# Class-key products with 64 moving columns, embedding products over 128 rows

## The chip, the cores and the metric

The kernel runs on one core of a Trainium2 chip. The metric is the device time of one execution in microseconds (us); lower is better. Three timed runs of the kernel before gave 2530.29, 2538.53 and 2542.85 us. The trace that is read here comes from one further, profiled execution of 2538.92 us, whose span from first to last instruction is 2537.2 us. TensorE's granted clock is given as a share of 2.4 GHz; the profile shows two levels, 1.00 (2.4 GHz) and 0.50 (1.2 GHz), and means of them over longer stretches.

## The reference

The model embeds 8 images of 1024 tokens with 29 features, puts a class token in front, and applies an attention layer, then a second attention and a mixture of 64 experts.

```python
emb = jnp.einsum('bsf,fd->bsd', x, W)            # f = 29, d = 128
h = concatenate([cls_tok, emb + pe])             # (8, 1025, 128)
h = h + attn(layernorm(h))                       # 8 heads of 16, with biases
h = h + ffn(layernorm(h))
# in ffn: layernorm, second attention, residual, layernorm, softmax router, top 2 of 64 experts,
# capacity per expert, gelu between two matmuls, weighted sum of both experts, residual
```

## The kernel before

One program issues the work of five engines by hand, with semaphores. The stages are a prologue, an attention part, and the experts. The attention part, from about 100 to 1970 us, has 16 slots, one for each batch and each of the two attentions: n = 4 pair + k, with k = 0 to 3. A slot has 8 heads x 8 chunks of 128 tokens = 64 steps. In each step TensorE multiplies for the row maxima of a head three further on (L569, 2 matmuls of 64 rows and 512 columns), for the scores (L596, likewise) and for the values (L606, 8 passes of 256 columns). VectorE reduces the maxima products over 1024 keys (L1090), ScalarE takes the exponential (L1011). Two buffers of PSUM hold maxima products, three banks are shared in turn by the scores and everything else.

Between these steps lies the other work, at places that the table STEP (for k = 3 and 0) and the table EARLY (for k = 1 and 2) fix by hand. TensorE, VectorE and ScalarE walk through the same order. A slot prepares the next one: the embeddings e0 and e1 (only at k = 3 and 0, steps 14 and 15), transposes of the normalised tokens, the projections q0, k0, q1, k1, the class token's products, the values v0 and v1 (L658, steps 48 and 50). A slot also finishes the one before: the transposes of the context, and the output projections o0 and o1 (L701, steps 6 and 7).

Two pieces of this are touched by the change:

- **The embedding**, in `prepare` of TensorE at L629. Each of e0 and e1 has four products of xT (the tokens, transposed, 29 partitions) with tokw (29 partitions). An fp32 product is two passes in the trace, so e0 has 8 and e1 has 8. VectorE adds the positions at L1161 into hb, which e1 waits for when the bank is wanted again, and at k = 0 VectorE itself waits there until the batch two before has left hb. SP loads xT for each batch (L415).
- **The class-key products** `ck`, L652 and L654, at step 34 for k = 1 and 2 and step 38 for k = 3 and 0. The class token's key is held as one column for each head in bdp, in a high and a low part: 16 columns. For each of 8 chunks, the high part of q is multiplied by these 16 columns, and then the low part of q, in the same 16 columns of PSUM: 16 matmuls, each of which loads its own 128 x 128 weights from qh or ql. The type is a rounded fp32 (F32R) with one pass. VectorE adds the two parts at L1182.

At the transposes of row maxima (L586, one for each head, in step 8h + 1) a slot can be measured in octets of steps. In the prologue TensorE also runs matmuls on ones that nothing reads (`warm`, L558), in counts from the table WARM; none of these stand in the attention part. VectorE's memsets and the constant loads of SP open the program; the load of xT follows SP's wait for the semaphore "clear".

Of the kernel before, what the change touches and what calls it, by code (L numbers as in the profile page):

```python
# [7 lines left out]
ALU = mybir.AluOpType  # L8
ACT = mybir.ActivationFunctionType
AX_X = mybir.AxisListType.X  # L10
# [6 lines left out]
P = 128  # L17
D = 128
H = 8
C = D // H  # L20
B = 8
S = 1024
NC = S // P
NT = NC + 1
F_IN = 29
# [11 lines left out]
def later(n):  # L37
# [4 lines left out]
HALF = 64  # L42
GRP = 3 * C
LAG = 2
WARM = {"start": 40, "e0": 2, "e1": 40, "nt0": 2, "nt1": 2, "q0": 4, "k0": 4, "q1": 4, "k1": 4, "ntc": 1, "qc": 4,
        "vc": 1, "v0": 2, "v1": 2, "cq0": 2, "cq1": 18, "pt": 1, "co": 1}
CLS_ROWS = 16
# [140 lines left out]
def build(nc, x, cls_tok, pe, tokW, wq1, wk1, wv1, bq1, bk1, bv1, wo1, bo1,  # L188
# [3 lines left out]
    with ctx:  # L192
        def sb(name, shape, dt=F32):
            return ctx.enter_context(nc.sbuf_tensor(name, shape, dt))
# [19 lines left out]
        iota1 = sb("iota1", [P, E])  # L214
        valid = sb("valid", [P, NT])
        pe_t = sb("pe_t", [P, NC, D])
        tokw = sb("tokw", [F_IN, D])
        wq = sb("wq", [P, 2, D])
        wk = sb("wk", [P, 2, D])
        wv = sb("wv", [P, 2, D])  # L220
# [15 lines left out]
        zero = sb("zero", [P, SC * ROW])  # L236


        xT = sb("xT", [F_IN, S])
        hb = sb("hb", [P, 2, NT, D])  # L240
        G = sb("G", [P, 2, NT, D])
        N = sb("N", [P, NT, D])
# [147 lines left out]
        @block.sync  # L390
        def _(sp):
            loads = [(ident[:, :], ident_d), (headmask[:, :], headmask_d), (headmaskT[:, :], headmaskT_d),
                     (iota1[:, :], iota_d), (valid[:, :], valid_d), (pe_t[:, :, :], pe), (tokw[:, :], tokW),
                     (wq[:, 0, :], wq1), (wk[:, 0, :], wk1), (wv[:, 0, :], wv1), (wo[:, 0, :], wo1),
                     (wq[:, 1, :], wq2), (wk[:, 1, :], wk2), (wv[:, 1, :], wv2), (wo[:, 1, :], wo2),
                     (bq[:, :], bq1), (bk[:, :], bk1), (bv[:, :], bv1),
                     (bo[:, :], bo1.broadcast_to([P, D])), (g1[:, :], ln1g), (c1[:, :], ln1b),
                     (g2[:, :], ln2g.broadcast_to([P, D])), (c2[:, :], ln2b.broadcast_to([P, D])),
                     (wrt[:, :], wr), (lower[:, :], lower_d), (b1t[:, :, :], b1), (token[:, :], token_d)]
            assert len(loads) == CONSTS  # L400
            for dst, src in loads:
                sp.dma_start(dst, src).then_inc(s["const"], 16)
            sp.wait_ge(s["clear"], 1)
            sp.dma_start(clst[0:1, :], cls_tok).then_inc(s["cls"], 16)
            sp.dma_start(xT[:, :], x[:, 0:S]).then_inc(s["x"], 16)
            sp.wait_ge(s["init"], 3)
            for h in range(H):

# [2 lines left out]

            def load_tokens(b):

                sp.dma_start(xT[:, :], x[:, bass.ds(b * S, S)]).then_inc(s["x"], 16)

            def stack(p, z=None):

# [117 lines left out]
        def _(pe_):  # L535
# [81 lines left out]
            def prepare(z, name):  # L617
# [28 lines left out]
                                    start=True, stop=True)  # L646
                elif name == "ck":
                    pe_.wait_ge(s["bd"], j + 1)
                    for c in range(NC):
                        o = psX[:, 2 * c * H:2 * (c + 1) * H]  # L650
                        cs = slice(c * P, (c + 1) * P)
                        pe_.matmul(o, qh[:, cs], bdp[:, 1, :, :].rearrange("p i h -> p (i h)"), start=True,  # L652
                                   stop=False)
                        mm = pe_.matmul(o, ql[:, cs], bdp[:, 1, :, :].rearrange("p i h -> p (i h)"), start=False,  # L654
                                        stop=True)
                elif name in ("v0", "v1"):
                    for c in range(4):
# [408 lines left out]
        def _(dve):  # L1066
            dve.sem_inc(s["p1u"], TAKEN_0)
            dve.memset(zero[:, :], 0.0)
            dve.memset(clst[:, :], 0.0).then_inc(s["clear"], 1)
            dve.memset(ones_bf[:, :], 1.0)  # L1070
            dve.memset(ones_f[:, :], 1.0)
# [58 lines left out]
            def prepare(z, name, link):  # L1130
# [42 lines left out]
                elif name in ("q0", "q1", "k0", "k1"):  # L1173

                    i = int(name[1])
                    cs = slice(512 * i, 512 * i + 512)
                    hi, lo, bias = (qh, ql, bq) if name[0] == "q" else (kh, kl, bk)
                    dve.wait_ge(s["hi"], 4 * j + (1 if name[0] == "q" else 2) + 2 * i)
                    dve.scalar_tensor_tensor(lo[:, cs], psX[:, :], bias[:, 0:1] if a == 0 else 0.0,
                                             hi[:, cs].bitcast(F32), ALU.add, ALU.subtract).then_inc(s["xfree"], 1)  # L1180
                elif name == "ck":
                    dve.tensor_reduce(mxu[:, w, :, :, 1], psX[:, 0:2 * NC * H].rearrange(  # L1182
                        "p (c i h) -> p h c i", i=2, h=H), AX_X, ALU.add).then_inc(s["xfree"], 1)
                elif name == "cc":
                    dve.tensor_copy(csc[:, 0:1], x.heads[:, 0:1]).then_inc(s["xfree"], 1)
                elif name == "pt":
                    dve.tensor_copy(pcT[:, :, 0:H], x.hc.rearrange("p (h c) -> p c h", c=NC)).then_inc(s["xfree"], 1)
                    link(dve.tensor_tensor(csc[:, 6:7], csc[:, 3:4], csc[:, 4:5], ALU.add))
                    dve.scalar_tensor_tensor(cmv[:, :], vcb[0:H, w, :], csc[:, 4:5], headmaskT[0:H, :], ALU.mult,
                                             ALU.mult)  # L1190
                    link(dve.reciprocal(csc[:, 7:8], csc[:, 6:7]))
                    for q in range(4):
                        dve.tensor_copy(crd[32 * q:32 * q + H, :], csc[:, 7:8])
                elif name == "co":
                    dve.tensor_tensor(cm[:, :], psX[:, 0:D], headmaskT[:, :], ALU.mult).then_inc(s["xfree"], 1)
                    dve.sem_inc(s["cmk"], 1)
# [599 lines left out]
```

## Time and profile before

| what | value |
|---|---|
| timed runs, median | 2538.53 us (2530.29 to 2542.85) |
| profiled execution, span | 2538.92 us, 2537.2 us |
| mean granted clock of TensorE | 0.944 |
| TensorE matmul busy | 2329.8 us, 92% |
| VectorE busy | 1903.5 us, 75% |
| ScalarE busy | 1574.9 us, 62% |
| embedding matmuls (L629) | 128, 21.9 us busy |
| class-key matmuls (L652, L654) | 128 and 128, 29.5 and 29.3 us busy |

Matmuls overlap one another, so TensorE's busy time isn't time at its peak; the distance between the starts of neighbouring matmuls tells more than the length of one. The windows view gives, for a stretch between two times, how long each engine was busy and the mean granted clock. The same steps in different slots can be laid side by side in it.

### The profile page before, as it was taken

How to read it: one execution, taken by the hardware profiler on the slowest of the kernel's cores; microseconds unless marked ns; L12 is line 12 of the kernel's file. 1: busy time of each engine (PE TensorE's matmuls, PEld its weight loads, DVE VectorE, ACT ScalarE, POOL GpSimd, SP SyncE). 2: the span in 40 equal slices, each digit the busy share in tenths (PEclk: the TensorE clock that was granted, in tenths of full speed). 3: DMA queues.
4: the chain of work that ended last, by engine and by line, in shares of the span. 5: the costliest groups of instructions: out<-in, count | busy, mean ns of one | idle time of the engine just before them, and what ended most of it. 6: DMA issues, size and time to landing. Idle time of an engine off the chain costs nothing. (4 is left out here: it accounts for less than half of the span.)

```text
span 2537.2 us, 58022 instructions
## 1 busy us (share of the span) xinstructions
PE 2329.8 (92%) x18253; PEld 1286.1 (51%) x18253; DVE 1903.5 (75%) x3602; ACT 1574.9 (62%) x3212; POOL 826.9 (33%) x1142
## 2 busy tenths in 40 slices
PE   7899999998899999998999999989999499999992
PEld 3334444443444444443444444434444299999992
DVE  2778788887878887877888888878895355656655
ACT  1277777776677777676787767767777043443430
POOL 4032020425230212525010325230122545565652
PEclk8699999999999999898999999999999799999996
DMA  5332213131312112121202131212111244443446
GB/s 168 68 103 71 52 24 53 34 56 36 55 31 44 39 39 48 40 47 30 52 19 52 32 57 30 52 22 40 29 24 29 69 122 125 125 135 122 139 129 229
DMA packets 116550, 169.32 MB, mean 67 GB/s; under 512 B 32231, under 2 KB 68203, under 8 KB 116288
## 3 DMA queue, kind: packets, MB, share of 16 engines
q1 hardware_dynamic: 95488, 130.37, 22.5%
q0 software_dynamic: 20800, 35.67, 4.3%
q8 instruction: 139, 2.28, 0.4%
q14 instruction: 123, 1.01, 0.1%
HBM read 70.61 MB, written 60.04 MB: 51 GB/s over the span
## 5 line engine op out<-in xcount | busy, mean ns | idle before, releaser
L1090 DVE TENSOR_REDUCE mxu<-ps 128x1 f32<-128x1024 f32 x1024 | 1237.9, 1218 | 192.3 <-PE ps L569 182.8
L1011 ACT ACTIVATE pr<-ps 128x512 f32<-128x512 f32 x2048 | 1108.1, 594 | 354.5 <-PE ps L596 330.6
L596 PE MATMUL ps<-qst,kst 64*128 64x512 f32 x2048 | 802.8, 469 | 21.0 <-ACT pr L1011 16.9
L569 PE MATMUL ps<-kst,qst 64*128 64x512 f32 x2048 | 791.2, 467 | 25.5 <-DVE mxu L1090 20.1
L606 PE MATMUL psV<-pr,vt 128*32 128x256 f32 x8192 | 677.2, 403 | 0.1
L569 PEld LDWEIGHTS ps<-kst,qst 64*128 64x128 f32 x2048 | 321.9, 194 | 331.7 <-DVE mxu L1090 155.4
L596 PEld LDWEIGHTS ps<-qst,kst 64*128 64x128 f32 x2048 | 332.5, 191 | 49.6 <-ACT pr L1011 31.2
L606 PEld LDWEIGHTS psV<-pr,vt 128*32 128x32 f32 x8192 | 163.8, 109 | 361.0 <-issue 261.9
L1620 POOL TENSOR_TENSOR Ut<-vcb,Ut 128x128 f32<-128x128 f32 x128 | 52.9, 417 | 844.5 <-ACT Ut L909 829.0
L1724 POOL DMA_INDIRECT shares<-hb,oidx x256 | 257.3, 1005 | 83.9 <-issue 83.6
L882 PE MATMUL ps<-ctxT,pr 128*128 128x128 f32 x2048 | 240.0, 276 | 0.3 <-DMA ctxT<-in_w 0.2
L882 PEld LDWEIGHTS ps<-ctxT,pr 128*128 128x128 f32 x2048 | 235.8, 192 | 3.2 <-DMA ctxT<-in_w 1.0
L1061 ACT ACT_TABLE_LOAD x32 | 41.1, 1283 | 299.0 <-PE ps L874 299.0
L1464 DVE CAST kh<-ps 128x512 fp32r<-128x512 f32 x64 | 44.0, 688 | 199.5 <-PE ps L864 199.3
L1061 ACT ACTIVATE pr<-ps,b1t 128x512 f32<-128x512 f32 x256 | 155.5, 696 | 0.7
L1651 POOL DMA_INDIRECT slots_in<-x2w,sidx x126 | 123.7, 982 | 40.0 <-issue 40.0
L872 PE MATMUL ps<-kh,qh 128*128 128x512 f32 x256 | 116.1, 454 | 6.5 <-DVE ql L1470 5.1
L873 PE MATMUL ps<-kh,ql 128*128 128x512 f32 x256 | 102.6, 401 | 0.0
L874 PE MATMUL ps<-kl,qh 128*128 128x512 f32 x256 | 102.3, 399 | 0.0
L872 PEld LDWEIGHTS ps<-kh,qh 128*128 128x128 f32 x256 | 79.6, 311 | 16.6 <-ACT pr L1061 16.0
L1627 POOL TENSOR_TENSOR ohs<-oh 128x576 bf16<-128x576 f32 x7 | 9.9, 1415 | 218.7 <-DVE oh L1245 218.7
L873 PEld LDWEIGHTS ps<-kh,ql 128*128 128x128 f32 x256 | 80.9, 316 | 0.2
(315 smaller groups left out, 2622.2 us busy)
## 6 DMA issues: line engine op xcount, KB each, us to landing
slots_in<-zero POOLq DMA_DIRECT2D x64, 264.0 KB, 3.9
N<-slots_in SPq DMA_DIRECT2D x64, 264.0 KB, 2.7
qst<-qh SPq DMA_DIRECT2D x256, 64.0 KB
kst<-kh SPq DMA_DIRECT2D x256, 64.0 KB
nT<-in_w SPq DMA_DIRECT2D x64, 256.0 KB, 2.9
ctxT<-in_w SPq DMA_DIRECT2D x64, 256.0 KB, 3.6
shares<-zero POOLq DMA_DIRECT2D x36, 256.0 KB, 2.4
qst<-ql SPq DMA_DIRECT2D x128, 64.0 KB
```

The lines of the kernel that those rows point to most:

```text
L569: pe_.matmul(ps[:, BANKS + 2 * (t % 2) + i, :], qst[half, h // 2, c * P:(c + 1) * P], kst[half, h // 2, 512 * i:512 * i + 512], start=True ...
L596: pe_.matmul(ps[:, z.bank((t, i)), :], kst[half, h // 2, c * P:(c + 1) * P], qst[half, h // 2, 512 * i:512 * i + 512], start=True, stop=Tr ...
L606: mm = pe_.matmul(psV[32 * j:32 * j + 32, 0:256], vt[:, w, c, h, :], pr[:, t % 4, 256 * j:256 * j + 256], start=(c == 0), stop=(c == NC - 1))
L872: pe_.matmul(ps[:, f, :], w1h[i][:, f:F:FC], xh[i], start=True, stop=False)
L873: pe_.matmul(ps[:, f, :], w1l[i][:, f:F:FC], xh[i], start=False, stop=False)
L874: pe_.matmul(ps[:, f, :], w1h[i][:, f:F:FC], xl[i], start=False, stop=True).then_inc(s["hp"], 1)
L882: mm = pe_.matmul(ps[:, 4 + i, c * P:(c + 1) * P], hid[i][:, f, c * P:(c + 1) * P], w2t[i][:, f, :], start=(f == 0), stop=(f == FC - 1))
L1011: act.activation(pr[:, t % 4, 512 * i:512 * i + 512], ps[:, z.bank((t, i)), :], ACT.Exp, scale=SCALE).then_inc(s["exp"], 1)
L1061: act.activation(hid[i][:, f, :], ps[:, f, :], ACT.Gelu_apprx_tanh, bias=b1t[:, f, bass.ds(e, 1)]).then_inc(s["gl"], 1)
L1090: dve.tensor_reduce(mxu[:, w, h, c, 0:1], ps[:, first:first + 2, :].rearrange("p b s -> p (b s)"), AX_X, ALU.max).then_inc(s["p1u"], 1)
L1651: pool.indirect_dma_start(out=slots_in, out_offset=bass.IndirectOffsetOnAxis(ap=sidx[rows_of, c, k:k + 1], axis=0), in_=rows[rows_of, c, : ...
L1724: pool.indirect_dma_start(out=shares, out_offset=bass.IndirectOffsetOnAxis(ap=oidx[:, i, c:c + 1], axis=0), in_=yout[i][:, c, :], in_offse ...
```

## The change

The class-key's 16 columns are read four times over with a stride of zero, so that the moving operand has 64 columns. The eight chunks then fill the whole PSUM bank, 512 columns in place of 128, and VectorE reads the first 16 columns of each 64. tokw and xT get 128 partitions. VectorE clears both at the start, SP's loads write the first 29 partitions, and tokw's load moves behind the wait for "clear" since it has to follow the memset. The embedding's matmuls then use 128 rows of the array, 99 of them with zeros.

```diff
+CK_COLS = 64
-        tokw = sb("tokw", [F_IN, D])
+        tokw = sb("tokw", [P, D])
-        xT = sb("xT", [F_IN, S])
+        xT = sb("xT", [P, S])
@@ SP, start
-                     (iota1[:, :], iota_d), (valid[:, :], valid_d), (pe_t[:, :, :], pe), (tokw[:, :], tokW),
+                     (iota1[:, :], iota_d), (valid[:, :], valid_d), (pe_t[:, :, :], pe),
-            assert len(loads) == CONSTS
+            assert len(loads) == CONSTS - 1
             sp.wait_ge(s["clear"], 1)
+            sp.dma_start(tokw[0:F_IN, :], tokW).then_inc(s["const"], 16)
             sp.dma_start(clst[0:1, :], cls_tok).then_inc(s["cls"], 16)
-            sp.dma_start(xT[:, :], x[:, 0:S]).then_inc(s["x"], 16)
+            sp.dma_start(xT[0:F_IN, :], x[:, 0:S]).then_inc(s["x"], 16)
@@ SP, load_tokens
-                sp.dma_start(xT[:, :], x[:, bass.ds(b * S, S)]).then_inc(s["x"], 16)
+                sp.dma_start(xT[0:F_IN, :], x[:, bass.ds(b * S, S)]).then_inc(s["x"], 16)
@@ TensorE, ck
                     pe_.wait_ge(s["bd"], j + 1)
+                    keys = bdp[:, 1, :, :].rearrange("p i h -> p (i h)").unsqueeze(1).broadcast_to(
+                        [P, CK_COLS // (2 * H), 2 * H])
                     for c in range(NC):
-                        o = psX[:, 2 * c * H:2 * (c + 1) * H]
+                        o = psX[:, CK_COLS * c:CK_COLS * (c + 1)]
                         cs = slice(c * P, (c + 1) * P)
-                        pe_.matmul(o, qh[:, cs], bdp[:, 1, :, :].rearrange("p i h -> p (i h)"), start=True,
+                        pe_.matmul(o, qh[:, cs], keys, start=True,
                                    stop=False)
-                        mm = pe_.matmul(o, ql[:, cs], bdp[:, 1, :, :].rearrange("p i h -> p (i h)"), start=False,
+                        mm = pe_.matmul(o, ql[:, cs], keys, start=False,
                                         stop=True)
@@ VectorE, start
             dve.memset(zero[:, :], 0.0)
+            dve.memset(tokw[:, :], 0.0)
+            dve.memset(xT[:, :], 0.0)
             dve.memset(clst[:, :], 0.0).then_inc(s["clear"], 1)
@@ VectorE, ck
-                    dve.tensor_reduce(mxu[:, w, :, :, 1], psX[:, 0:2 * NC * H].rearrange(
-                        "p (c i h) -> p h c i", i=2, h=H), AX_X, ALU.add).then_inc(s["xfree"], 1)
+                    dve.tensor_reduce(mxu[:, w, :, :, 1], psX.rearrange(
+                        "p (c r i h) -> p r h c i", c=NC, i=2, h=H)[:, 0], AX_X, ALU.add).then_inc(s["xfree"], 1)
```

## Rows read from the trace of the kernel before

**Rows 1.** The page: busy time by engine, and the granted clock in 40 slices.
```profile
PE 2329.8 (92%) x18253; PEld 1286.1 (51%) x18253; DVE 1903.5 (75%) x3602; ACT 1574.9 (62%) x3212; POOL 826.9 (33%) x1142
...
PEclk8699999999999999898999999999999799999996
```

**Rows 2.** The page, costliest groups: one of VectorE.
```profile
L1090 DVE TENSOR_REDUCE mxu<-ps 128x1 f32<-128x1024 f32 x1024 | 1237.9, 1218 | 192.3 <-PE ps L569 182.8
```

**Rows 3.** Windows view: stretch length, busy (count) by engine, PEclk, DMA. Around class-key groups.
```profile
1344.63:1357.37 12.74, 12.74 (x121) 6.32 (x117) 10.94 (x18) 9.14 (x21) 0.99 (x2) 1.00 0.60 102
387.60:401.50 13.90, 13.90 (x121) 6.69 (x117) 10.95 (x18) 9.13 (x21) 0.99 (x2) 0.88 0.60 107
1813.43:1827.23 13.80, 13.80 (x121) 6.65 (x117) 10.81 (x18) 9.13 (x20) 0.42 (x1) 0.88 0.51 87
864.64:879.98 15.34, 15.34 (x122) 7.07 (x118) 11.10 (x18) 9.14 (x21) 0.99 (x2) 0.78 0.56 98
1457.25:1471.30 14.05, 14.05 (x127) 7.40 (x127) 11.82 (x22) 9.39 (x21) 0.99 (x2) 1.00 0.61 104
1108.82:1124.03 15.21, 15.21 (x127) 7.70 (x127) 11.82 (x22) 9.39 (x21) 0.99 (x2) 0.89 0.59 98
981.12:996.63 15.51, 15.49 (x127) 8.12 (x127) 11.83 (x22) 9.46 (x21) 0.99 (x2) 0.89 0.61 103
```

**Rows 4.** Windows view, same columns: before and after falls of the clock.
```profile
388.00:391.40 3.40, 3.40 (x32) 2.59 (x30) 2.29 (x3) 1.53 (x5) 0.00 (x0) 1.00 0.51 88
391.40:394.80 3.40, 3.40 (x22) 1.14 (x22) 1.58 (x4) 1.55 (x4) 0.99 (x2) 0.50 0.33 68
1067.20:1070.70 3.50, 2.23 (x20) 1.26 (x20) 1.96 (x4) 1.43 (x3) 3.34 (x5) 0.99 0.00 0
1070.70:1077.50 6.80, 6.24 (x32) 3.18 (x32) 5.15 (x10) 2.17 (x4) 3.96 (x3) 0.50 0.29 89
586.00:589.40 3.40, 0.80 (x10) 0.16 (x8) 0.00 (x0) 1.08 (x2) 3.32 (x2) 1.00 0.00 0
```

**Rows 5.** Windows view, same columns: two octets of steps with an embedding in them.
```profile
454.37:482.73 28.36, 26.47 (x222) 11.25 (x219) 26.75 (x47) 21.12 (x47) 14.19 (x25) 0.94 0.08 23
...
932.80:962.51 29.71, 27.92 (x222) 11.75 (x219) 26.95 (x47) 21.12 (x47) 14.19 (x25) 0.89 0.07 22
...
1059.65:1090.21 30.56, 27.78 (x222) 12.26 (x219) 26.18 (x47) 21.13 (x47) 16.50 (x29) 0.89 0.08 23
```

**Rows 6.** Windows view, same columns: value groups (192.80, 1836.90), an output projection.
```profile
192.80:202.50 9.70, 9.70 (x86) 4.88 (x82) 6.50 (x9) 7.23 (x17) 2.55 (x5) 1.00 0.59 115
1836.90:1846.60 9.70, 9.70 (x86) 4.85 (x82) 6.49 (x9) 7.23 (x17) 0.42 (x1) 1.00 0.49 82
340.00:348.20 8.20, 7.93 (x73) 4.40 (x69) 7.34 (x17) 5.05 (x11) 0.00 (x0) 1.00 0.01 3
```

**Rows 7.** Groups of TensorE by shape: busy us, mean ns of one, idle before.
```profile
L658 PE MATMUL ps<-wv,nT 128*128 128x128 f32 x256 | 38.7, 296 | 0.0
...
L652 PE MATMUL ps<-bdp,qh 128*128 128x16 f32 x128 | 29.5, 259 | 0.5 <-DVE bdp L1171 0.5
...
L629 PE MATMUL ps<-tokw,xT 29*128 29x128 f32 x128 | 21.9, 319 | 13.8 <-DVE hb L1161 11.7 <-DMA xT<-in_x 2.1
...
L666 PE MATMUL ps<-kh,bdp 128*8 128x512 f32 x32 | 12.7, 398 | 3.7 <-DVE Ux L1108 3.2 <-ACT vt L963 0.3 <-ACT pc L969 0.2
```

**Rows 8.** Timeline: start us, us, engine, line, operation, shapes, count, idle before.
```profile
1.14 0.50 DVE L1068 MEMSET zero<- 128x528 f32 x1 [1.14 <-PEq L1786]
...
13.81 0.25 SPq L405 DMA_DIRECT2D xT<-in_x  x1
...
20.37 1.12 PE L629 MATMUL ps<-tokw,xT 29*128 29x128 f32 x8 [2.05 <-DMA xT<-in_x]
...
1346.18 0.28 PE L652 MATMUL ps<-bdp,qh 128*128 128x16 f32 x1
...
1347.88 0.26 PE L654 MATMUL ps<-bdp,ql 128*128 128x16 f32 x1
```

## The prediction

> **What bounds the kernel now.** I read the page first. TensorE is the busiest engine [rows 1], but a busy share alone doesn't make it the limit, so the costliest groups came next: the row reduction of the maxima products, L1090, is VectorE's largest item, and nearly all of its idle time (182.8 of 192.3 us) ends when the matmul of L569 ends [rows 2]. The steps of one attention slot go round between TensorE and VectorE with two buffers of maxima, so a stretch in which TensorE is slow is lost and isn't made up. That leads to TensorE's clock. The PEclk row [rows 1] has slices at 0.8 and at 0.7 among the others of the attention part. That is a mean over 63 us each, so it can hide short stretches at a much lower clock.
>
> I then asked the windows view where these stretches are. It shows the following pattern. Around the class-key group at 389 us, the granted clock is 1.00 (2.4 GHz) up to 391.4 and 0.50 (1.2 GHz) right after it, while TensorE is busy for the whole 3.40 us on both sides [rows 4]. So the engine hadn't been idle. What it had been doing was 16 class-key matmuls whose moving operand has 16 columns. Twice the loss of the mean clock times the length of a row of [rows 3] is the time at half clock in it: 2 x 0.12 x 13.90 = 3.3 us for a short fall, 2 x 0.22 x 15.34 = 6.7 for a long one. Of the 15 class-key groups of the attention part twelve are followed by a fall, nine by a short one and three by a long one (the third of these in the first slot). After the two embedding groups (29 rows of the array in use) of the seven batches embedded inside the attention part, the clock falls in five cases, and in a sixth, at 589, it falls after a stretch in which TensorE was busy for only 0.80 of 3.40 us [rows 4]. After the 15 pairs of value groups (L658, 128 rows and 128 columns) and the 15 pairs of output projections (L701, likewise) it never falls: all those windows stand at 1.00 [rows 6]. Embedding and value matmuls have the same number of columns and the same place between score matmuls, and differ in rows. So both few columns and few rows go with a fall.
>
> **What a fall costs.** This can be read by comparing the same eight steps of a slot, from one transpose of the row maxima (L586) to the next, with the class-key group in between [rows 3]. In the middle slots of a pair (k = 1, 2) these take 12.74 us with no fall, 13.90 with a short one (four such cases, from 13.80 to 13.90) and 15.34 with a long one. In the other slots they take 14.05 us with no fall and 15.21 to 15.51 with a short one (five cases). VectorE's busy time is the same in each kind (10.94, 10.95, 11.10), so nothing else is in the difference. A short fall costs about 1.2 us and a long one 2.6. There are direct controls for what the kernel does without the fall, so nothing has to be guessed of what comes late next.
>
> **The change, part by part.**
>
> Class-key products (L652, L654): 64 columns where there were 16. In time, the sixteen of a group start within 1.70 us, 15 distances of 0.113 us, with 16 columns each [rows 8], and each matmul loads its own 128-column weights. The nearest row for more columns of this type is L666 with 512, whose matmuls have a mean of 398 ns beside 259 for L652 [rows 7]. By the slope between the two, (398 - 259) / 496 = 0.28 ns a column, 48 columns are 13 ns. Bounds: 0 to 13 ns for 256 matmuls, 0 to 3.4 us. I take 0: what sets the pitch now doesn't look like the 16 columns, since 16 at L666's 398 ns for 512 would be 12 ns of the 110. The weight load, which every one of them has and whose size stays, is the likely one. A gain in their own time is excluded, as there is as much to load and more to stream. In clock, all twelve falls away give 9 x 1.2 + 3 x 2.6 = 18.6 us. VectorE's reduction at L1182 reads 128 values in both kernels.
>
> Embedding products (L629): tokw and xT get 128 partitions, 99 of which hold zeros. A pass with 128 rows isn't longer than one with 29: L658, 128 rows by 128 columns, has a mean of 296 ns, L629 with 29 rows 319 [rows 7]; cost 0, and the ends are 0 on both sides, as the columns stay 128. In clock: over two octets of steps, a batch with a short fall takes 28.36 us, one with a long fall 29.71 [rows 5], so a short one again costs some 1.3 and the undisturbed time would be about 27.1. The first kind occurs twice, the second once: 2 x 1.2 + 2.6 = 5.0 us. Two further batches (slots k = 0) have a long fall each, 30.56 us in [rows 5], but there TensorE waits for VectorE between the two embedding groups (busy 2.23 of 3.50 us before the fall [rows 4]), and filling rows doesn't fill a wait. I count them at half, 1 x 2.6, with 0 to 5.2 as bounds. The batch at 589 stays.
>
> Prologue: two more memsets on VectorE before the semaphore "clear". The nearest row is 0.50 us for 528 columns [rows 8], so 128 + 1024 columns are about 1.1 us. The queue of SP reaches the load of xT only at 13.81 us, behind the 27 constant loads [rows 8], and VectorE's memset of the 528 columns ended at 1.64, so the later "clear" makes no one wait there. tokw's load moves from the 7th to the 27th place of that queue and is still ahead of xT's, whose landing ends TensorE's wait at 20.37 [rows 8]. The other memsets and the warm-up shift by 1.1 us in front of the same wait. Cost 0, and at most 1.1 us if this cover is gone. The prologue's own class-key and embedding groups are followed by falls too, but among waits and warm-up matmuls; I count 0, bound 3 us gained.
>
> Sum against the profiled execution's 2538.92 us (span 2537.2; the median of the three timed runs is 2538.53, so both scales agree within 0.4): 18.6 + 5.0 + 2.6 = 26.2 us off, 2512.7, say **2513**.
>
> **A rule against it.** The class-key rows show a fall with TensorE busy throughout [rows 4]. The Trainium skill, "TensorE: Matmul & The Clock Gate", section "HAM oscillation — how this bites in real kernels", has the clock return to half after idle gaps of the engine, and its remedy is to close gaps; by that reading alone, padding a group that has no gap changes nothing, and the time would be 2539. The trace speaks against taking it so narrowly, since busy 3.40 of 3.40 us was followed by 0.50. The same page, in the note on the peak-current limiter in "Seeing it yourself", says that another throttle doesn't trip on all-zero operands, since it is driven by current; were the clock's measure of that kind, the 99 zero rows would count for nothing and only the class-key part would pay: 2538.9 - 18.6 = 2520.
>
> **Rivals.**
> A. *Only the columns count* (the zero rows draw nothing). For it: nothing in this trace has zero rows of that number to look at. Against: embedding and value groups differ by rows alone. 2538.9 - 18.6 = 2520. Chance 0.15.
> B. *Only the rows count*, and the class-key group has its falls for another reason than its few columns. For it: the group's matmuls use all 128 rows, and its pitch, the time for each weight load, stays. Against: value groups load the same weights at 128 columns and have no fall [rows 6]. 2538.9 - 5.0 - 2.6 = 2531. Chance 0.08.
> C. *The change doesn't do what it says*: neither padding moves the clock, or the falls come a little later instead, at the next thin group (the class context, L677 to L682) or wait. For it: 0.80 of 3.40 us busy was followed by a fall as well [rows 4], so waits have their own falls, and they stay. Against: where a class-key group had no fall, none came soon after either, 12.74 and 14.05 us at 1.00 [rows 3]. 2539. Chance 0.13.
> D. *Slower*: streaming the wider operand takes the place of the weight load as what sets the pitch, and the class-key falls stay. The place is the 240 class-key matmuls inside the attention part. Were 64 columns of a narrow matmul four times as dear each as those of L666, they would take 4 x 398 x 64 / 512 = 199 ns [rows 7], 86 more than the pitch of 113: 240 x 0.086 = 21 us. With the embedding's gain alone that is 2538.9 + 21 - 7.6 = 2552. From 32 ns a matmul on it is slower than before if the columns gain nothing (7.6 us / 240), from 109 ns on if all falls go (26.2 / 240). The slope of 0.28 ns a column speaks against it. Chance 0.07.
> The forecast itself, with all or nearly all twelve falls gone, has 0.57, and its own range is 2500 to 2524: down for the half-counted batches, the prologue and luck with the falls that aren't touched, up for two or three class-key falls that stay, 3.4 us of columns and the 1.1 of the prologue.
>
> **How the numbers follow.** Other falls, at the class context and at TensorE's waits, remain, and where they land shifts with everything before them; they are worth 1.2 to 2.6 each, and two more or fewer are 5 us. The range that should hold the time 8 times in 10 goes from 2499 to 2537: it takes in A and B and leaves out D, half of C and a little below. Half a per cent, about what a measurement of this kernel can tell from no change, is 12.7 us, so "faster" is below 2525.8: nearly all of the forecast, nearly all of A, little of B: 0.54 + 0.13 + 0.02 = 0.69. "Same": the rest of these, most of B and C: 0.23. "Slower": D and a little of C, 0.08.
>
> **What would show it.** In the changed kernel's windows, the stretches from transpose to transpose around the class-key groups should be 12.7 us (k = 1, 2) and 14.1 (k = 3, 0) in at least ten of the twelve cases, at 1.00; the pitch of L652 and L654 should stay at 0.11 us; the two octets around an embedding should be near 27.1 us at 1.00 for k = 3. The mean clock of the core should rise. If the class-key stretches keep 13.9 and 15.3 at 0.88, B or C holds; if the embedding's keep 0.94, A. The prediction is wrong as a whole if the falls go and the stretches don't get shorter, or if as many falls appear elsewhere.

## The result, and the profile after

Over seven runs the changed kernel takes 2520.86 us in the median (2516.59 to 2523.05), the kernel before 2531.04 (2530.29 to 2542.85). The ratio is 0.994, with a 95% interval of 0.9923 to 0.9956: faster by 0.6%. The two medians themselves are 10.2 us apart (0.4%), and the forecast of 2513 is missed by 8 us. The profiled execution took 2520.86 us with a span of 2519.1, so its span is 18.1 us below that of the one profiled before; 26.2 had been forecast. Four more runs of the kernel before brought its median from 2538.53 down to 2531.04. The trace that the prediction rests on belongs to one of the longer executions.

The page of the changed kernel, the lines that answer to [rows 1, 2]:

```profile
PE 2304.4 (91%) x18253; PEld 1280.0 (51%) x18253; DVE 1901.4 (75%) x3604; ACT 1574.6 (63%) x3212; POOL 825.8 (33%) x1142
...
PEclk8699999999999999998999999999999799999996
...
L1096 DVE TENSOR_REDUCE mxu<-ps 128x1 f32<-128x1024 f32 x1024 | 1238.1, 1218 | 168.0 <-PE ps L571 158.9
```

TensorE is busy for 25 us less with the same number of matmuls, and VectorE's wait for the maxima products fell from 182.8 to 158.9 us. The mean granted clock rose from 0.944 to 0.957.

The windows view of the changed kernel, with the columns of [rows 3]: length, busy time of PE, PEld, DVE, ACT and POOL, granted clock, DMA. These are the same eight steps around a class-key group, for k = 1 (278.56) and k = 2 (856.96), for k = 3 (498.00, 968.89), and for the first slot:

```profile
278.56:291.31 12.75, 12.75 (x121) 6.32 (x117) 10.95 (x18) 9.14 (x21) 0.98 (x2) 1.00 0.61 112
...
498.00:512.07 14.07, 14.07 (x127) 7.39 (x127) 11.70 (x22) 9.30 (x21) 0.99 (x2) 1.00 0.61 103
...
856.96:869.71 12.75, 12.75 (x121) 6.32 (x117) 10.94 (x18) 9.13 (x21) 0.99 (x2) 1.00 0.61 107
968.89:983.02 14.13, 14.13 (x127) 7.47 (x127) 11.79 (x22) 9.40 (x21) 0.99 (x2) 1.00 0.62 103
...
167.71:183.50 15.79, 13.93 (x123) 6.75 (x123) 12.36 (x22) 9.47 (x21) 2.53 (x5) 0.95 0.68 141
```

All fourteen stretches behind the first slot stand at 1.00. What took 13.90 and 15.34 us in [rows 3] takes 12.75, and what took 15.21 to 15.51 takes 14.07 to 14.14. These are the times of the undisturbed stretches of the kernel before, to a hundredth or a tenth. In the first slot a short fall is left, and it comes where TensorE had been waiting.

The same view over two octets of steps with an embedding in them, at k = 3 (451.60, 922.59) and at k = 0 (572.49, 1043.45), to be read against [rows 5]:

```profile
451.60:479.31 27.71, 25.40 (x223) 11.33 (x219) 26.56 (x47) 20.98 (x47) 14.16 (x25) 1.00 0.07 23
922.59:950.28 27.69, 25.38 (x222) 11.33 (x219) 26.56 (x47) 20.96 (x47) 14.16 (x25) 1.00 0.07 23
...
572.49:605.34 32.85, 27.16 (x222) 12.38 (x219) 25.50 (x47) 20.96 (x47) 18.70 (x31) 0.90 0.10 30
1043.45:1076.15 32.70, 27.36 (x222) 12.50 (x219) 25.58 (x47) 20.99 (x47) 18.48 (x31) 0.90 0.08 24
```

At k = 3 the falls are gone. At k = 0 they aren't, and the stretch that took 30.56 us before [rows 5] now takes 32.70. How this is to be read is said below, with the chain on GpSimd.

The timeline of the changed kernel around one class-key group (first and last matmul), and the groups of TensorE by shape (busy us, mean ns):

```profile
858.51 0.30 PE L656 MATMUL ps<-bdp,qh 128*128 128x64 f32 x1
...
860.20 0.28 PE L658 MATMUL ps<-bdp,ql 128*128 128x64 f32 x1
```

```profile
L656 PE MATMUL ps<-bdp,qh 128*128 128x64 f32 x128 | 29.8, 279 | 0.6 <-DVE bdp L1177 0.6
...
L631 PE MATMUL ps<-tokw,xT 128*128 128x128 f32 x128 | 22.2, 326 | 19.0 <-DVE hb L1167 16.2 <-DMA xT<-in_x 2.7
```

Sixteen matmuls start within 1.69 us where it was 1.70 [rows 8]. Each is 20 ns longer (279 against 259 [rows 7]) and none starts later for it.

**Where the 18.1 us are.** Sums of differences between the two traces, the same steps side by side: the fifteen class-key stretches gave 17.2 us, the three pairs of octets at k = 3 gave 3.4 (28.36, 29.71 and 28.42 against 27.7), the three at k = 0 took 3.2 more (34.09, 30.56 and 30.48 against 32.85, 32.70 and 32.73), and the rest of the sixteen slots gave 2.8; that makes 20.2 from the first score matmul to the last slot's end. The prologue is 1.45 us longer and the part behind the attention 0.65.

### The profile page after: what moved, and what is told of

The parts are those of the page before. It is cut to its first block and busy times, and to the rows that moved or that the text cites. A ratio compares the mean times of both kernels' runs of the same rounds, so it can differ in the third digit from the quotient of the medians.

```text
span 2519.1 us, 58024 instructions
## 1 busy us (share of the span) xinstructions
PE 2304.4 (91%) x18253; PEld 1280.0 (51%) x18253; DVE 1901.4 (75%) x3604; ACT 1574.6 (63%) x3212; POOL 825.8 (33%) x1142
## 5 line engine op out<-in xcount | busy, mean ns | idle before, releaser
L1096 DVE TENSOR_REDUCE mxu<-ps 128x1 f32<-128x1024 f32 x1024 | 1238.1, 1218 | 168.0 <-PE ps L571 158.9
L598 PE MATMUL ps<-qst,kst 64*128 64x512 f32 x2048 | 790.7, 462 | 20.0 <-ACT pr L1015 16.0
L571 PE MATMUL ps<-kst,qst 64*128 64x512 f32 x2048 | 776.0, 459 | 26.8 <-DVE mxu L1096 21.3
L608 PE MATMUL psV<-pr,vt 128*32 128x256 f32 x8192 | 665.3, 397 | 0.1
L571 PEld LDWEIGHTS ps<-kst,qst 64*128 64x128 f32 x2048 | 316.3, 191 | 328.3 <-DVE mxu L1096 159.0
L876 PEld LDWEIGHTS ps<-kh,qh 128*128 128x128 f32 x256 | 79.5, 311 | 16.8 <-ACT pr L1065 16.2
L878 PEld LDWEIGHTS ps<-kl,qh 128*128 128x128 f32 x256 | 79.7, 311 | 0.3
```

What stands on the lines that cost most here:

```text
L571: pe_.matmul(ps[:, BANKS + 2 * (t % 2) + i, :], qst[half, h // 2, c * P:(c + 1) * P], kst[half, h // 2, 512 * i:512 * i + 512], start=True ...
L598: pe_.matmul(ps[:, z.bank((t, i)), :], kst[half, h // 2, c * P:(c + 1) * P], qst[half, h // 2, 512 * i:512 * i + 512], start=True, stop=Tr ...
L608: mm = pe_.matmul(psV[32 * j:32 * j + 32, 0:256], vt[:, w, c, h, :], pr[:, t % 4, 256 * j:256 * j + 256], start=(c == 0), stop=(c == NC - 1))
L876: pe_.matmul(ps[:, f, :], w1h[i][:, f:F:FC], xh[i], start=True, stop=False)
L878: pe_.matmul(ps[:, f, :], w1h[i][:, f:F:FC], xl[i], start=False, stop=True).then_inc(s["hp"], 1)
L1096: dve.tensor_reduce(mxu[:, w, h, c, 0:1], ps[:, first:first + 2, :].rearrange("p b s -> p (b s)"), AX_X, ALU.max).then_inc(s["p1u"], 1)
```

## The experiments

### The change's two halves, and a second trace of each kernel

The changed kernel was run once more, and beside it each half of the change alone.

> The changed kernel once more, so that its parts can be read against it on one chip. Theory (the clock falls after thin matmuls, the paddings take these falls away, and what they free between a batch's scatter and the second embedding group at k = 0 is lost in GpSimd's chain of 32.3 to 32.7 us): ratio to the kernel before about 0.995, class-key stretches 12.75 us (k = 1, 2) and 14.1 (k = 3, 0), no fall after a class-key group. Rival (the falls moved by chance of where they lie in time): some of the twelve stretches at 13.9 or 15.3 again.

Measured: 2522.02 us (2518.76 to 2523.49, 6 runs) against 2536.34 for the kernel before (23 runs), ratio 0.9933 (0.9911 to 0.9955). The fourteen class-key stretches are 12.60 to 12.75 and 14.07 to 14.16 us at 1.00 again, and the three pairs at k = 3 take 27.73. So the class-key stretches and the pairs at k = 3 repeat well. The pairs at k = 0 don't: 29.60, 30.75 and 32.70 us where the first trace had 32.85, 32.70 and 32.73.

The class-key's half alone has 64 columns and the embedding as it was. Against the changed kernel, without the lines of the loads and memsets:

```diff
-        tokw = sb("tokw", [P, D])
+        tokw = sb("tokw", [F_IN, D])
-        xT = sb("xT", [P, S])
+        xT = sb("xT", [F_IN, S])
```

> 64 columns in the class-key products, embedding as before (29 rows). Theory (columns and rows act each on their own group): all class-key stretches at 12.75 and 14.1 us with clock 1.00, the three pairs of octets with an embedding at k = 3 still 28.4 to 29.7 us; some 10 to 13 us of the change's gain, ratio about 0.996. Rival (only a common effect of both paddings): falls after class-key groups stay in several slots, ratio 0.999.

Measured: 2528.02 us (9 runs), ratio 0.9956 (0.9939 to 0.9972). The windows view of this kernel, two class-key stretches and two pairs of octets with an embedding at k = 3:

```profile
856.48:869.23 12.75, 12.75 (x121) 6.32 (x117) 10.95 (x18) 9.14 (x21) 0.99 (x2) 1.00 0.59 112
922.11:951.82 29.71, 27.91 (x223) 11.85 (x219) 26.85 (x47) 21.12 (x47) 14.19 (x25) 0.89 0.07 22
450.29:478.67 28.38, 26.48 (x222) 11.24 (x219) 26.80 (x47) 21.12 (x47) 14.18 (x25) 0.94 0.07 23
```

All fourteen class-key stretches are undisturbed, and all three embeddings at k = 3 have their falls, of the same 28.4 and 29.7 us as in [rows 5]. The gain is 8.3 us between medians, somewhat less than the 10 to 13 expected.

The embedding's half alone has 128 rows and the class-key products as they were. Against the changed kernel, without the end of the class-key's loop and VectorE's reduction:

```diff
+                    keys = bdp[:, 1, :, :].rearrange("p i h -> p (i h)")
-                        o = psX[:, CK_COLS * c:CK_COLS * (c + 1)]
+                        o = psX[:, 2 * c * H:2 * (c + 1) * H]
```

> 128 rows with 99 zeros in the embedding, class-key products with 16 columns as before. Theory (rows count, also where they hold zeros): the pairs of octets with an embedding at k = 3 take 27.7 us at clock 1.00, the class-key stretches mostly 13.9 and 15.3 as in the kernel before; ratio about 0.998. Rival (zero rows draw nothing, and the embedding's falls went only because everything before them moved): 28.4 to 29.7 us again in at least two of the three.

Measured: 2528.2 us (12 runs), ratio 0.9965 (0.995 to 0.9981), 8.1 us below the kernel before, where a ratio of 0.998 was expected. The same view:

```profile
384.25:398.17 13.92, 13.92 (x121) 6.56 (x117) 10.95 (x18) 9.13 (x21) 0.99 (x2) 0.88 0.59 104
858.22:873.55 15.33, 15.33 (x122) 7.07 (x118) 11.09 (x18) 9.12 (x20) 0.99 (x2) 0.78 0.55 98
926.39:954.09 27.70, 25.40 (x222) 11.34 (x219) 26.57 (x47) 20.95 (x47) 14.15 (x25) 1.00 0.08 23
```

It is the mirror image: eleven of the fifteen class-key groups are followed by a fall, and the three embeddings at k = 3 are clean at 27.70 us. So columns and rows act each on their own group, and rows act although 99 of the 128 hold zeros. Of the 8.1 us between medians the three pairs show only 2 to 3.4 (by either trace of the kernel before); where the rest lies stays open.

The Trainium skill, in "TensorE: Matmul & The Clock Gate", section "Seeing it yourself", has all-zero operands leave the peak-current limiter alone. The clock's falls here don't follow such a measure, since 99 rows of zeros beside the 29 of data were enough to keep the clock up.

The rows aren't the whole condition. At k = 3 TensorE waits 0.95 us for VectorE between e0 and e1. Timeline of the kernel before and of the changed kernel, and the windows view of the kernel before over the pair in the first slot:

```profile
1420.94 1.12 PE L629 MATMUL ps<-tokw,xT 29*128 29x128 f32 x8 [0.95 <-DVE hb L1161]
...
462.31 1.13 PE L631 MATMUL ps<-tokw,xT 128*128 128x128 f32 x8 [0.94 <-DVE hb L1167]
...
122.10:148.11 26.01, 24.96 (x222) 11.11 (x219) 24.04 (x39) 20.76 (x46) 3.88 (x12) 1.00 0.01 2
```

With the wait and 29 rows the clock fell (TensorE was busy for 72% of the 3.4 us ahead); with the same wait and 128 rows it didn't; and in the first slot, with 29 rows and no wait, it didn't either, in none of the four traces with 29 rows. So it looks as if few rows and a wait were both needed; the first slot differs in more than the wait, and no run changes the wait alone.

### A smaller dose

Against the changed kernel, without VectorE's reduction, which follows the columns:

```diff
-CK_COLS = 64
+CK_COLS = 32
-                        mm = pe_.matmul(x4[:, c, :], xT[:, (4 * i + c) * P:(4 * i + c + 1) * P], tokw[:, :],
+                        mm = pe_.matmul(x4[:, c, :], xT[0:HALF, (4 * i + c) * P:(4 * i + c + 1) * P], tokw[0:HALF, :],
```

> Both paddings at a lower dose: the class-key products with 32 columns, the embedding over 64 rows. Theory (the amount of work that passes through the array decides, not that a padding is there): some falls after class-key groups and embeddings come back, a third to two thirds of the twelve and of the three; ratio 0.996 to 0.999. Rival (any padding is enough): the same stretches and the same ratio as the changed kernel, 12.75, 14.1 and 27.7 us.

Measured: 2527.26 us (2521.19 to 2531.6, 9 runs), ratio 0.9955 (0.9938 to 0.9971). A third to two thirds of the falls were expected back. Windows view, three class-key stretches, and a pair of octets with an embedding:

```profile
383.58:397.48 13.90, 13.90 (x121) 6.57 (x118) 10.96 (x18) 9.14 (x21) 0.99 (x2) 0.88 0.63 108
749.11:763.05 13.94, 13.94 (x121) 6.68 (x117) 10.95 (x18) 9.13 (x21) 0.99 (x2) 0.88 0.58 107
857.75:871.63 13.88, 13.88 (x122) 6.60 (x118) 10.95 (x18) 9.14 (x21) 0.99 (x2) 0.88 0.60 109
924.50:952.16 27.66, 25.12 (x222) 11.29 (x219) 26.51 (x47) 20.97 (x47) 14.19 (x25) 1.00 0.07 23
```

With 32 columns falls come back after four of the fourteen class-key groups behind the first slot (three shown, the fourth 15.24 us), all of them short. With 64 rows none comes back at the embeddings at k = 3. The dose matters for the columns, as the theory had it; for the rows half was already enough, against what it expected. The rival that any padding does it is out for the columns.

### The kernel before once more

> The kernel before once more, for a second trace of it. Theory (the padded kernels' gain is that of falls after thin matmuls, and how many there are depends on where the groups lie in time): 8 to 13 of the 15 class-key stretches at 13.8 us or more, and a span of 2529 to 2540 us. Rival (the first trace, at 2537.2 us, was a kernel with unusually many falls): 5 or fewer such stretches in a run some 8 us shorter.

Measured: one run of 2533.09 us, span 2531.4. Windows view, three class-key stretches and an embedding at k = 3:

```profile
385.10:398.96 13.86, 13.86 (x121) 6.59 (x118) 10.94 (x18) 9.13 (x21) 0.99 (x2) 0.88 0.58 103
626.28:640.34 14.06, 14.06 (x127) 7.40 (x127) 11.81 (x22) 9.39 (x21) 0.99 (x2) 1.00 0.59 100
1447.84:1463.15 15.31, 15.31 (x126) 7.67 (x127) 11.81 (x22) 9.40 (x21) 0.98 (x2) 0.89 0.60 101
451.79:480.11 28.32, 26.43 (x223) 11.40 (x219) 26.76 (x47) 21.20 (x47) 14.15 (x25) 0.94 0.08 23
```

Nine of the fifteen groups have a fall here, as the theory expected, and none of the fourteen behind the first slot a long one; in the trace of the prediction it was twelve, three of them long. Behind the first slot that is 8 x 1.2 = 9.6 us here against 9 x 1.2 + 2 x 2.6 = 16.0 there, and the spans differ by 5.8. So the number of falls in one and the same kernel varies between two executions, and with it the time by several us. The rival's five or fewer isn't what the trace has, but its point, that the first trace had many falls, holds in part.

### The chain on GpSimd that hides TensorE's time at k = 0

Before the second embedding group at k = 0 TensorE waits for VectorE, which waits for GpSimd. Timeline of the changed kernel, the start of the batch's scatter, the two embedding groups and VectorE's wait between them (start, us, engine, line, idle before):

```profile
554.26 0.19 POOL L1653 TENSOR_TENSOR tick<-tick 128x1 f32<-128x1 f32 x1 [7.73 <-issue]
...
579.88 1.16 PE L631 MATMUL ps<-tokw,xT 128*128 128x128 f32 x8
...
585.96 0.23 DVE L1166 COPY hb<-clst 128x128 f32<-128x128 f32 x1 [4.86 <-POOL G L1561]
...
586.93 2.04 PE L631 MATMUL ps<-tokw,xT 128*128 128x128 f32 x8 [4.66 <-DVE hb L1167]
```

From the first to the last line it is 32.67 us. In the trace before it is 32.73, and over the three such slots of the two traces of either full kernel and of the two half changes it lies between 32.29 and 32.73, whatever the clock does in between (up to 32.81 in the other two kernels that keep this order and all 18 scatters). GpSimd issues 18 scatters, 1.29 us apart, and then normalises the batch.

So the length of the pair at k = 0 by itself misleads: it depends on how much of these 32.3 to 32.7 us lies ahead of the pair. Windows view of the second trace of the kernel before, two pairs, and of the changed kernel, two pairs:

```profile
574.43:607.63 33.20, 27.50 (x222) 12.51 (x219) 25.59 (x47) 21.00 (x47) 18.69 (x31) 0.90 0.09 29
1048.87:1081.84 32.97, 27.50 (x222) 12.31 (x219) 25.53 (x47) 21.10 (x47) 18.60 (x31) 0.90 0.08 24
...
575.22:604.82 29.60, 25.65 (x223) 11.49 (x219) 26.90 (x47) 20.98 (x47) 16.79 (x29) 1.00 0.09 28
1043.96:1074.71 30.75, 26.71 (x223) 11.95 (x219) 27.15 (x47) 20.96 (x47) 17.50 (x29) 0.94 0.08 24
```

Here the three pairs of the changed kernel are 6.0 us shorter in all, in the first two traces they were 3.2 longer. Counted from the scatter's start to the end of the pair, the slots take 52.31, 51.39 and 51.22 us in the trace before and 51.08, 50.94 and 50.97 after: 1.9 us less, and 2.1 less in the second traces.

To take this cover away, both kernels were run with 10 of the 18 scatters in the first six batches. This leaves out the tokens of chunks 5 to 8 of these batches, which then don't reach the experts; it is an experiment and no version to be used. The line that shortens them:

```diff
-                        scatter(2 * z.pair if z.k == 3 else 2 * z.pair - 1)
+                        scatter(2 * z.pair if z.k == 3 else 2 * z.pair - 1, some=range(5), short=True)
```

> The kernel before, with 10 of the 18 scatters of each of the first six batches (chunks 0 to 4 only; the tokens of chunks 5 to 8 of these batches don't reach the experts). Theory (GpSimd's chain, tick to second embedding group 32.3 us, sets the end of that stretch at k = 0): the chain is 8 x 1.29 = 10.3 us shorter, TensorE's wait ahead of the second embedding group at k = 0 (2 to 5 us) goes, and so does ScalarE's 3.2 us wait for GpSimd at k = 1; three of each make some 20 to 25 us less than before, ratio near 0.991. Rival (the wait is for VectorE's own work): no gain, ratio 1.000.

> The changed kernel with the same 10 of 18 scatters. Theory (what the paddings free in the stretches that GpSimd sets was lost there): against the other short kernel it gains more than the changed kernel gains over the one before, 18 to 25 us in place of 14. Rival (nothing was hidden, the falls were only priced too high): 14 us or less.

Measured: 2505.25 us (2499.4 to 2506.43, 4 runs), ratio 0.9878 (0.986 to 0.9896), and 2485.96 us (2483.87 to 2491.62, 5 runs), ratio 0.9819 (0.9803 to 0.9836). The windows view over the pair of octets with an embedding at k = 0, of the kernel before with fewer scatters:

```profile
573.32:601.69 28.37, 26.46 (x222) 11.24 (x219) 26.70 (x47) 21.12 (x47) 14.19 (x25) 0.94 0.07 22
1039.73:1067.96 28.23, 26.44 (x222) 11.24 (x219) 26.67 (x47) 21.13 (x47) 14.20 (x25) 0.94 0.07 22
```

and of the changed kernel with fewer scatters:

```profile
570.53:598.26 27.73, 25.40 (x223) 11.34 (x219) 26.56 (x47) 20.98 (x47) 14.20 (x25) 1.00 0.07 23
1031.23:1058.97 27.74, 25.41 (x222) 11.34 (x219) 26.59 (x47) 20.97 (x47) 14.20 (x25) 1.00 0.08 23
```

Without the long chain the stretches at k = 0 look like those at k = 3: 28.2 to 28.4 us with a fall, 27.73 without, and both paddings work in them. TensorE's wait of 4.7 us is 0.9 us. The eight scatters less bring the kernel before down by 29.6 us, where 20 to 25 were expected. Fewer scatters also move less data, so not all of this need be the chain. The short kernel before also has the one exception at the rows: its first pair at k = 3, with 29 rows and the wait of 0.94 us, took 27.71 us at 1.00. The other five pairs behind its first slot have their falls. Whether the whole change is worth more in the short kernels, the times don't settle: 19.3 us between the medians, against 14.3 for the full kernels, but the two ratios to the kernel before divide to 0.994, as for the full ones. What is shown is the stretch: fixed at 32.3 to 32.7 us with the chain, free to follow the clock without it.

### Two attempts to start later

TensorE comes too early to the second embedding group, so I moved the group, its statistics and the first projections at k = 0, and then also the normalised tokens at k = 1, where ScalarE waits 3.2 us for GpSimd. Both versions start from the changed kernel.

```diff
+LATE = {
+    "e0": 16, "e1": 18, "stat1a": 19, "stat1b": 20, "stat1c": 21,
+    "n1": 24, "n2": 24, "n3": 24, "n4": 24, "n5": 25, "n6": 25, "n7": 26, "n8": 26, "n0": 27,
+    "nt0": 25, "nt1": 28, "q0": 29, "k0": 30, "q1": 32, "k1": 33,
+}
+    if k == 0:
+        return LATE.get(name, STEP[name])
```

> The changed kernel with the embedding, its statistics, and the first projections one to three steps later at k = 0 alone. Theory (GpSimd's chain of 32.3 us sets when the second group may start, and TensorE stands still for 4.7 us since it comes too early in its order): the wait shrinks to under 1.5 us and no fall follows the embedding at k = 0; 3 x 2 to 3 x 5 us less than the changed kernel, so a ratio to before of 0.988 to 0.991. Rival (what comes after waits as long instead, at the projections): same as the changed kernel, 0.993.

Measured: 2532.69 us (11 runs), ratio 0.9993 (0.998 to 1.0005), so 11 us above the changed kernel. TensorE's waits of this kernel between 550 and 690 us (us in total, times, longest):

```profile
PE ps L646 <- ACT mT L928: 3.7, 1, 3.7
PE ps L580 <- DVE mxu L1105: 2.1, 5, 0.7
PE ps L597 <- DVE hb L1176: 2.0, 1, 2.0
```

The wait went from 4.7 to 2.0 us as intended, and another of 3.7 us took its place at the transposes of the tokens, as the rival had it. The first slot, which has no scatter in front of it and now has the late places too, grew from 110.9 to 119.5 us. The class-key stretch at k = 0 took 18.19 us in one slot and 16.6 and 16.8 in the others where it was 14.07, since the projections now lie in it.

The second version adds to this:

```diff
+    if k == 1 and name in EARLY and name not in ("ck", "cc"):
+        return EARLY[name] + 2
+    if k == 1 and name in ("ck", "cc"):
+        return EARLY[name] + 1
```

> As the last, and at k = 1 everything from the normalised tokens to the class token's products one or two steps later. Theory (ScalarE's wait of 3.2 us for GpSimd's normalisation, which stops TensorE for 2.75 us and is followed by a fall, comes of being two steps early): another 3 x 2 to 3 x 5 us, ratio 0.983 to 0.988. Rival (the stacking transfers of q and k come too late for the next slot's first maxima and hold TensorE there): no gain or a loss against the last.

Measured: 2538.19 us (12 runs), ratio 1.0011 (0.9996 to 1.0025), another 5.5 us longer. ScalarE's wait for GpSimd went from 3.2 to 0.6 us, but the four class-key stretches at k = 1, which took 12.60 to 12.75 us, take 15.9 to 18.9, each with a fall. Windows view of one:

```profile
757.18:773.42 16.24, 14.53 (x125) 7.15 (x122) 11.29 (x22) 9.19 (x21) 0.98 (x2) 0.89 0.61 110
```

TensorE waits in these stretches (busy for 14.53 of 16.24 us), and the 64 columns don't keep the clock up there. Neither version is of use. The places of this order aren't free: a wait at one is a collision at the next.

### A thin group at a slot's end

Against the changed kernel:

```diff
-                    pe_.matmul(x.col, cm[:, :], crd[:, :], start=True, stop=False)
-                    mm = pe_.matmul(x.col, cmv[:, :], crd[0:H, :], start=False, stop=True)
+                    o = psX[:, 0:P]
+                    pe_.matmul(o, cm[:, :], crd[:, 0:1].broadcast_to([P, P]), start=True, stop=False)
+                    mm = pe_.matmul(o, cmv[:, :], crd[0:H, 0:1].broadcast_to([H, P]), start=False, stop=True)
```

> The changed kernel with the last products of the class context (L685, L686) at 128 moving columns where there was one. Theory (the falls that are left follow waits of TensorE, not thin matmuls): nothing changes, ratio to before 0.993 as for the changed kernel. Rival (thin matmuls at the end of a slot still cost falls): some 5 us less, ratio 0.991.

Measured: 2522.71 us (2519.71 to 2525.99, 6 runs), ratio 0.9952 (0.9934 to 0.997). The changed kernel had 2522.02 and 0.9933 in its own set, so there is no gain to be seen. The falls that are left in the attention part of the changed kernel follow stretches like this one (windows view, before and after the fall at 584.6):

```profile
581.20:584.60 3.40, 1.07 (x12) 0.22 (x10) 0.00 (x0) 1.08 (x2) 3.32 (x2) 0.99 0.00 0
584.60:591.40 6.80, 4.47 (x22) 2.81 (x24) 4.06 (x8) 1.08 (x2) 5.79 (x6) 0.50 0.29 89
```

TensorE was busy for 1.07 of 3.40 us. In the 3.4 us ahead of each of the thirteen falls left in this trace it was busy for 12 to 60%. In the second trace of the changed kernel two falls behind the class context came after 79 and 92%, so a wait isn't always the larger part there. In the trace before, twelve of the 28 falls came with TensorE busy for 99% or more, and these were the class-key's. The Trainium skill ("TensorE: Matmul & The Clock Gate", section "HAM oscillation — how this bites in real kernels") has the clock go back to half after the engine has stood idle. What is left in the first trace of the changed kernel fits this in direction, at 12 to 60% busy; the twelve that the padding took away don't, or the time would have stayed.

## Why the prediction was right, and where not

The direction, the range (2499 to 2537 for 2520.86) and the mechanism hold, with a condition left out at the rows. The size was 26 us from the profiled execution and came out as 18 there, and as 10 between the medians.

- **What a fall costs, and that it goes** (12.74 against 13.90 and 15.34 us). Right: 12.75 us in every stretch at k = 1 and 2. Of 18.6 us, 17.2 came. The step that missed is only the first slot, where a short fall stays behind a wait.
- **No cost of the columns and rows in TensorE's own time.** Right: 1.69 us for sixteen starts where it was 1.70. The slower rival, in which 64 columns set the pitch, is excluded by that.
- **Rows.** The prediction laid the falls at the embeddings to the 29 rows, since value groups "differ in rows". They also differ in the wait between the two groups of an embedding, and the seventh embedding, in the first slot, has 29 rows, no wait and no fall. Rows were the part that could be changed, and changing them was enough; but the step left out the wait.
- **The embeddings at k = 3** were to give 5.0 us and gave 3.4. The step took the distance between a long and a short fall, 1.35 us, for the cost of a short one, and so came to "about 27.1" for the undisturbed time. It is 27.7, so a short fall costs 0.6 to 0.7 there and a long one 2.0. The row for this was at hand: VectorE is busy for 26.75 of 28.36 us in [rows 5], and 26.56 of 27.71 now. Where VectorE is nearly full, TensorE's lost time is most likely covered in part; no run changes VectorE's work alone to show it. In the class-key's stretch VectorE has 10.9 of 12.7 us.
- **The embeddings at k = 0** were counted at half of their falls, 2.6 us. In the pair's own stretch they took 3.2 us more; counted from the scatter's start they gave 1.9 (the rest of the sixteen slots then took 2.3 more). That this is near the forecast is luck, since the half in it stood for no mechanism. "Filling rows doesn't fill a wait" was right as far as it went. What the step missed is that the stretch has an end of its own: 32.3 to 32.7 us from the scatter's start, set by GpSimd's chain. What TensorE gains ahead of it, it waits out in front of it; only what comes after the second group counts. The experiment with fewer scatters shows the chain as the cause. In the trace before, falls in the octets ahead of this pair took time that would otherwise have been waited: the second group came 4.22 us behind the first at 1067, and comes 6.69 behind it now, at 1050.85.
- **The prologue** was put at 0, with 1.1 us as its bound if the cover went. It took 1.45 us more. Timeline of the changed kernel:

```profile
1.94 0.91 DVE L1074 MEMSET xT<- 128x1024 f32 x1 [0.16 <-issue]
...
13.87 0.25 SPq L407 DMA_DIRECT2D xT<-in_x  x1
...
20.98 1.70 PE L631 MATMUL ps<-tokw,xT 128*128 128x128 f32 x8 [2.74 <-DMA xT<-in_x]
```

The memset took the 0.91 us that its estimate had, and the load's issue stands where it stood (13.87 against 13.81 [rows 8]), so nothing waits for "clear", as forecast. The landing is 0.6 us later, and as much again comes from the clock, which is at 0.61 over the first embedding group where it was at 1.00 (1.70 us against 1.12). A second execution of the changed kernel reached its first score matmul at 107.88 us, which is where the kernel before was (107.62 and 108.17), so this isn't a cost of the change.
- **The base.** The sum was made against one execution of 2538.92 us and then laid on the median of three runs, 2538.53, as if both were the kernel's usual time. In four sets of runs its median is 2531.0, 2536.3, 2534.8 and 2534.5, and a second trace has 8 class-key falls behind the first slot where the first had 11. This makes the gain smaller, 10 to 14 us between medians, and doesn't touch the time of the changed kernel, which has none of these falls left behind the first slot: its runs lie within 6.5 us, those of the kernel before within 12.6.

The rival that only the columns count (2520) gives nearly the measured number and is wrong: the embedding's half alone is faster (ratio 0.9965, 0.995 to 0.9981) and takes the falls at k = 3 away. That the number agrees is chance: the class-key's first slot, k = 3, k = 0 and the prologue each gave less than forecast.

## What to carry to other kernels

A group of matmuls with few columns can be followed by a fall of TensorE's clock while the engine is never idle, and one with few rows when a short wait comes with it. Look in the windows view at what the engine did in the stretches ahead of each fall, and compare the same steps with and without one, which gives the price directly. Filling unused columns or rows is free as long as something else, here most likely the weight load, sets the pitch; but the gain ends where another engine is nearly full or a chain on a third engine sets the end, so measure the length of such chains in both kernels. The pattern of such falls differs from one execution to the next, so take a second trace before adding them up. And where a chain has a fixed length, count from its start: a stretch cut inside it can seem to lose what was gained before it.

## What the runs showed of the hardware

- TensorE's clock fell to 0.50 after stretches with TensorE busy for 99% or more, at 16 matmuls of 16 columns, in 12 of 15 cases in one trace and in 8 of 15 in another (a ninth fall there came after a wait). With 32 columns it fell in 4 of the 14 cases behind the first slot, and with 64 in none of them, in the two traces of the changed kernel and the one with the class-key's half alone. Where a group of 64 columns was moved into a stretch with waits (k = 1 of the last version), it fell in 4 of 4.
- Rows that hold zeros count as rows at the embeddings of k = 3: 64 rows with 29 of data were enough to keep the clock up. With 29 rows it fell in all nine cases of three traces (the two of the kernel before and that of the class-key's half) and in two of three in the short kernel before, each time after a wait of 0.93 to 0.95 us; in the first slot, without a wait, it didn't fall.
- Going from 16 to 64 moving columns cost 20 ns in each matmul's length and nothing in the distance between starts, 0.113 us.
- A fall of 3.4 us costs 1.15 us in a stretch in which TensorE is busy throughout, 0.6 to 0.7 where VectorE is busy for 26.6 of 27.7 us, and nothing between a scatter and the end of GpSimd's chain.
- Two executions of one kernel had 28 and 21 falls in the attention part, and spans 5.8 us apart.
